# Expert stages of a hybrid block: 19 gathers ahead of the first scatter, and four smaller moves

### What does this kernel compute?

```python
xf = x.reshape(-1, Cc)                                   # 2048 tokens of 128
logits = jax.nn.relu(xf @ Wr1 + br1) @ Wr2 + br2         # 8 experts
gates = jax.nn.softmax(logits, axis=-1)
tg, ti = jax.lax.top_k(gates, K)                         # K = 2
tg = jax.nn.softmax(tg / K, axis=-1)
out = jax.nn.silu(xf @ Ws1 + bs1) @ Ws2 + bs2            # shared part, width 512
for e in range(E):
    h = jax.nn.silu(xf @ We1[e] + be1[e]) @ We2[e] + be2[e]
    w = jnp.sum(tg * (ti == e), axis=-1)
    out = out + w[:, None] * h
x = x + out
```

### What does the change do?

Gathers 16, 17 and 18 are queued ahead of the first scatter, and each later gather stands three places earlier among the scatters. The conversion of the addresses (`trow`) is written ahead of two additions of shared chunks and most of the block table. Layer 2 of shared chunk 2 writes bank 7 and that of chunk 3 bank 6 (before: 4 and 5), the addition of chunk 2 to X moves from ahead of the blocks to behind block 8, and layer 1 of chunk 3 from blocks 1 to 4 to blocks 12 to 15. The SiLU table is loaded behind the normalized rows and their transposed copies. The diff, cut:

```diff
-        NB, UB, WR = NQ + NE - 1, 16, 4
+        NB, UB, WR, AHEAD = NQ + NE - 1, 16, 4, 3
+        LAST = 3 * WR
...
+        def sum_bank(c):
+            return bank[(4, 5, 7, 6)[c]]
...
             ln_root(a, ln_set(ln, NCH - 1))
-            table(ACT.Silu)
             for c in (range(0, NCH, 2) if k else (NCH - 1,)):
                 ln_rows(a, ln, c, f["st"])
             for c in range(NCH):
                 a.wait_ge(f["tr"], c + 1 + k * RUN["tr"])
                 nc.scalar.activation(xT[:, cols(c)], bank[XB[c]][:], ACT.Copy).then_inc(f["xt"], 1)
+            table(ACT.Silu)
...
-                if 1 <= n <= NI:
-                    shared(NCH - 1, n - 1)
+                if LAST <= n < LAST + NI:
+                    shared(NCH - 1, n - LAST)
...
             for n in range(UB):
                 gather(n)
+            for n in range(UB, UB + AHEAD):
+                gather(n)
             for n in range(NQ):
                 scatter(n)
-                if n + UB < NQ:
-                    gather(n + UB)
+                if n + UB + AHEAD < NQ:
+                    gather(n + UB + AHEAD)
...
-            add_shared(0)
-            add_shared(1)
             nc.vector.tensor_copy(coef[:, 0, :], cnt[:]).then_inc(f["g"], 1)
...
             then(nc.vector.tensor_scalar(endb[:], endb[:], float(3 << 22), None, ALU.add))
+            v.wait_ge(f["ic"], (k + 1) * RUN["ic"])
+            nc.vector.tensor_scalar(trow[:], bank[6][:, 0:NQ], -1.0, 0.0, ALU.add, ALU.max).then_inc(f["tr_i"], 1)
+
+            add_shared(0)
+            add_shared(1)
             then(nc.vector.tensor_scalar(endb[:], endb[:], float(3 << 22), NQ - 1.0, ALU.subtract, ALU.min))
...
-
-            v.wait_ge(f["ic"], (k + 1) * RUN["ic"])
-            nc.vector.tensor_scalar(trow[:], bank[6][:, 0:NQ], -1.0, 0.0, ALU.add, ALU.max).then_inc(f["tr_i"], 1)
...
-            add_shared(2)
...
                 if n + WR - 1 < NB:
                     weights(n + WR - 1)
+                if n == 2 * WR:
+                    add_shared(2)
...
                 for b in bs:
+                    if c == NCH - 1 and b == 1:
+                        pe.wait_ge(f["x"], NCH - 1 + k * RUN["x"])
...
                 if c == NCH - 1:
-                    pe.wait_ge(f["by"], (k + 1) * RUN["by"])
-                elif c >= 2:
-                    pe.wait_ge(f["x"], c - 1 + k * RUN["x"])
+                    pe.wait_ge(f["tr_i"], (k + 1) * RUN["tr_i"])
...
-            pe.wait_ge(f["x"], 3 + k * RUN["x"])
+            pe.wait_ge(f["x"], 2 + k * RUN["x"])
...
-                if 1 <= n <= NI:
-                    shared1(NCH - 1, (n - 1,))
+                if LAST <= n < LAST + NI:
+                    shared1(NCH - 1, (n - LAST,))
```

More of the change, by code:

```diff
@@ L561, in add_shared @@
                 v.wait_ge(f["l2"], c + 1 + k * RUN["l2"])
-                nc.vector.tensor_tensor(X[:, chunk(c), :], bank[4 + c % 2][:].rearrange("p (n c) -> p n c", c=C),
+                nc.vector.tensor_tensor(X[:, chunk(c), :], sum_bank(c)[:].rearrange("p (n c) -> p n c", c=C),
                                         X[:, chunk(c), :], ALU.add).then_inc(f["x"], 1)
-            add_shared(0)
-            add_shared(1)
             nc.vector.tensor_copy(coef[:, 0, :], cnt[:]).then_inc(f["g"], 1)
@@ L686, in shared2 @@
                 if c == NCH - 1:
-                    pe.wait_ge(f["by"], (k + 1) * RUN["by"])
-                elif c >= 2:
-                    pe.wait_ge(f["x"], c - 1 + k * RUN["x"])
+                    pe.wait_ge(f["tr_i"], (k + 1) * RUN["tr_i"])
                 for n in range(CT):
                     for b in range(NI):
-                        last = nc.tensor.matmul(bank[4 + c % 2][:, n * C:(n + 1) * C],
+                        last = nc.tensor.matmul(sum_bank(c)[:, n * C:(n + 1) * C],
                                                 hsT[c % 2][:, b, n * P:(n + 1) * P], w2[:, b, :],
```

### What did one profiled run look like?

How to read it: one execution, slowest core, us unless ns; L and a number is a source line. 1 busy time by engine, 2 the same in 40 slices (tenths; PEclk the granted TensorE clock), 3 DMA queues, 4 the chain that set the end, 5 groups by cost and what they waited for, 6 DMA issues and landing times.

```text
span 772.8 us, 14364 instructions
## 1 busy us (share of the span) xinstructions
PE 659.2 (85%) x4481; PEld 459.2 (59%) x4493; DVE 538.8 (70%) x1293; ACT 484.4 (63%) x1217; POOL 391.4 (51%) x388
## 2 busy tenths in 40 slices
PE   4895897997997977989988599999999959899891
PEld 2453443544444424779987376667666636799791
DVE  4585798897997993845544678777767747645455
ACT  4758887795895865247655356766666552376560
POOL 4905799788787882074775121022221001547770
PEclk9996799998999998999999589999999979999996
DMA  7800000000000002011112200000000020111115
GB/s 173 247 1 0 1 0 1 0 1 1 1 0 2 0 1 110 1 49 33 52 53 64 84 1 2 1 2 2 1 2 1 2 83 27 32 35 50 52 50 170
DMA packets 24850, 26.84 MB, mean 35 GB/s; under 512 B 5605, under 2 KB 17434, under 8 KB 24778
## 3 DMA queue, kind: packets, MB, share of 16 engines
q1 hardware_dynamic: 20458, 17.29, 7.5%
q0 software_dynamic: 4320, 8.64, 3.8%
HBM read 16.48 MB, written 9.44 MB: 34 GB/s over the span
## 4 chain that ended last, share of the span: by engine, by line
PE 44%; DVE 15%; DMA 3%; issue 2%; ACT 2%; POOL 1%; DVEq 0%; SPq 0%; POOLq 0%
PE banks L753 8%; PE banks L762 8%; PE banks L1093 7%; PE banks L1126 3%; PE banks L1819 3%; PE banks L1107 3%; PE banks L1098 2%; DMA arena<-results 1%; DVE X L657 1%; PE banks L681 1%; DMA arena<-rows_x,trow 1%; DVE arena L556 1%; DVE conv L1610 1%; DVE st_six L280 1%; PE banks L1114 1%
## 5 line engine op out<-in xcount | busy, mean ns | idle before, releaser
L1308 POOL TENSOR_TENSOR conv<-conv,bcr 128x512 f32<-128x512 f32 x128 | 160.2, 1276 | 31.3 <-DVE conv L1610 29.2
L1610 DVE TENSOR_TENSOR_SCAN conv<-decay,banks 128x512 f32<-128x512 f32 x128 | 149.4, 1202 | 18.3 <-PE banks L1819 8.9
L1819 PE MATMUL banks<-conv,ident 128*128 128x512 f32 x256 | 142.8, 641 | 15.3 <-DVE xnT L1617 10.5
L853 ACT ACTIVATE arena<-banks,ngm 128x128 f32<-128x128 f32 (+1 forms) x256 | 86.6, 422 | 69.4 <-DVE ngm L923 69.4
L449 POOL DMA_INDIRECT arena<-rows_x,trow x64 | 63.6, 993 | 65.1 <-DVE trow L580 46.2
L418 ACT ACTIVATE conv<-banks,arena 128x128 f32<-128x128 f32 x240 | 68.4, 368 | 38.3 <-PE banks L753 37.4
L1434 ACT ACTIVATE decay<-arena,Am 128x510 f32<-128x510 f32 x128 | 84.7, 711 | 0.3 <-DVE Am L1633 0.3
L762 PE MATMUL banks<-we,conv 128*128 (+1 forms) x624 | 84.1, 278 | 0.7 <-ACT conv L418 0.7
L455 POOL DMA_INDIRECT results<-arena,trow x64 | 65.2, 1020 | 36.2 <-DVE arena L610 18.1
L1023 POOL TENSOR_SCALAR arena<-arena,own 128x256 f32<-128x256 f32 x28 | 25.3, 920 | 111.0 <-ACT arena L879 111.0
L762 PEld LDWEIGHTS banks<-we,conv 128*128 128x128 f32 x624 | 77.2, 194 | 1.2 <-ACT conv L418 1.1
(11 more groups left out here) (255 smaller groups left out, 1246.0 us busy)
## 6 DMA issues: line engine op xcount, KB each, us to landing
rows_x<-D SPq DMA_DIRECT2D x16, 256.0 KB, 2.4
arena<-results SPq DMA_DIRECT2D x8, 512.0 KB, 6.9
we<-in_L_ffn_We SPq DMA_DIRECT2D x1, 2048.0 KB
we<-in_L_ffn_We SPq DMA_DIRECT2D x8, 256.0 KB
X<-in_L_attn_a_x SPq DMA_DIRECT2D x4, 256.0 KB, 3.7
arena<-rows_x,trow POOLq DMA_INDIRECT x64, 2.6
results<-arena,trow POOLq DMA_INDIRECT x64, 2.3
out<-X SPq DMA_DIRECT2D x4, 256.0 KB, 2.3
```

The costliest lines, as they stand in the source:

```text
L853: last = nc.scalar.activation(PR[:, t % 2, j, at:at + kw], score_bank(t, j)[:, at:at + kw], ACT.Exp, bias=ngm[:, t % 2, h, qt, w:w + 1])
L1308: nc.gpsimd.tensor_tensor(hst[:, u, :], hst[:, u, :], Csb[:, i % 2, :], ALU.mult).then_inc(m3_hc, 1)
L1610: nc.vector.tensor_tensor_scan(hst[:, u, :], decay[:, u, :, :].rearrange("p b t -> p (b t)"), src[:], 0.0, ALU.mult, ALU.add).then_inc(m3_ ...
L1819: nc.tensor.matmul(bank[4 + h][:], ident[:], hst[:, u, :], start=(m == 0 and u < 2), stop=(m == NP - 1 and u >= 2)).then_inc(m3_ns, 1)
```

### How long did it take before?

| quantity | value |
|---|---|
| time, median of 3 runs | 774.4 us (771.52 to 775.38) |
| the profiled execution: its time, its span | 774.61 us, 772.8 us |
| TensorE, matmuls busy | 659.2 us (85%) |
| VectorE busy | 538.8 us (70%) |
| ScalarE busy | 484.4 us (63%) |
| GpSimd busy | 391.4 us (51%) |
| gathers, `L449` | 64, mean 993 ns |
| scatters, `L455` | 64, mean 1020 ns |
| layer 1 of a block, `L753` on the chain that ended last | 8% of the span |
| layer 2 of a block, `L762` on that chain | 8% of the span |

### What was expected?

The prediction took TensorE to set the expert stages' pace, 1.895 us a block, stalled by GpSimd's 2.66 us pairs. Terms 5.3 + 1.2 + 1.0 = 7.5 us a stage, 15 for two, gave 759.5 us, range 754 to 767.

### What happened to the run time?

Run time went down by 1.5%.

The kernel after takes 762.2 us (median of 4 runs, 760.39 to 762.91) against 773.9 us before in the same comparison (771.52 to 775.38): ratio 0.9848, 95% interval 0.9817 to 0.9879. The profiled execution took 762.58 us with a span of 760.8 us, 12.0 us less than before.

The account below looks back on a forecast made before the run.

Parts of the forecast that it names:

- The stall, 5.3 us a stage: Expert stages' late blocks: three more gathers in GpSimd's idle time leave 13 pairs and remove TensorE's stall, 5.3 us a stage.
- 1.2 us for addresses and no wait: Stage start: addresses skip 1.28 us of additions, TensorE's 0.95 us wait goes, expert list about 0.7 later; 1.2 us net.
- 1.0 us for the table: Between norm root and rows: the 1.28 us SiLU table load moves behind the rows, which start about 1.0 us earlier.
- 1.28 and 0.95 less 0.7: Stage start, us: additions ahead of the addresses, TensorE's wait for the third addition, less the delay of VectorE's expert list.
- 15 us for two stages: Both expert stages: 5.3 + 1.2 + 1.0 = 7.5 us each, 15 us for two, giving 759.5 us.
- The other side: End of expert stages: scatters caused the stall, GpSimd's 2.66 us pairs still hold the end, later list costs 0.7; about 776 us.

### Why the gain was 12 us and not 15

**Main cause.** GpSimd's queue held the expert blocks up: 16 gathers, idle until the first scatter was ready, and from there a scatter with each gather at 2.66 us a pair, slower than TensorE's 1.895 us a block. The change ends that stall: nine late blocks take 17.12 us in the first stage, 22.51 before, and 17.06 in the second, 22.23 before. With the order of the gathers and the place of the shared chunk put back and the rest of the change kept, the stall was back (5.5 and 5.3 us), the expert stages became 9.9 us longer (271.2 against 261.2 us, of which 1.2 us are a fall of the clock at the start of the stage, told below) and the kernel took 768.2 us instead of 762.2. The 6.5 us by which these stages were still shorter than before the change go with the moves at their start (addresses, table), which were not tried one by one.

**The stall, 5.3 us a stage: right.** The prediction said that three gathers more fit into GpSimd's idle time and that this removes the stall. On the kernel before, the three gathers alone did so (nine blocks in 17.28 us, both stages 11.3 us shorter). Its dates held too: first scatter near 351 us (349.03), last gather near 384 (382.55), last scatter near 409 (409.98, 0.78 us behind VectorE's last result). What it did not say is that the late shared chunk by itself ends over half of the stall: with the gathers and the chunk both put back the first stage lost 5.5 us, with the gathers alone put back 2.1 us (nine blocks in 19.18 us), and both stages were only 3.3 us longer than after the change. Between these two kernels only the chunk's place differs, and the first scatter came 56.7 and 53.4 us after the norm root (60.2 before the change, where the start had not been moved either).

**The start, 1.2 us for addresses and no wait, 1.0 us for the table: right in size.** From norm root to addresses the first stage took 31.23 us before and 29.0 to 29.2 in four of the five kernels that had these moves, that is 2.0 to 2.2 us for the table and the address order together, against 2.2 forecast. (The forecast's own terms for the addresses, 1.28 and 0.95 less 0.7, make 1.5 and not 1.2.) In the profiled kernel after, the fifth, it was 27.84: TensorE's granted clock stayed at 1.00 from 296 to 304 us, where the kernel before had 0.79. The other four had 0.75 to 0.79 there, so this extra 1.3 us is not owed to the moves; it was luck of that execution. In the second stage the first gather came 34.1 us after the root before, and 31.0 to 31.9 in all five. The table load itself is 1.28 us in the traces, with the next activation 0.01 us behind it. The Trainium skill ("ScalarE: Activation LUTs", section "What ACT_TABLE_LOAD costs") gives about 1283 ns for the load, with which the trace agrees, and about 1380 ns of drain beside it, which shows on this chain neither ahead of the load nor behind it. From norm root to the first normalized row it was 1.72 us before and 0.74 after, so moving the load brought the rows forward by 0.98 us.

**The step that failed: 15 us for two stages, taken off 774.4 with all else as it was.** The stages came near the 15: 16.4 us between the two profiled kernels, of which 1.3 are the luck with the clock, and 14.1 us between the two kernels with dead matmuls (below). What was missing is a term for the stage between them: the attention got 4.5 us longer. TensorE idles about 10 us between the last shared chunk and the attention; its granted clock falls to 0.50 and rises again only well into the attention. Before the change the attention's first 18.8 us lay at that level, after it the first 27.4 us: TensorE resumed 8.6 us earlier, and the clock came back at the same instant in both traces, about 450.4 us. Half of 8.6 us is 4.3. That the clock carries the 4.5 us was shown by holding it: with dead matmuls (their result is not read) in the gap, 12 without the change and 15 with it, the granted clock stayed at 1.00 until 2 to 4 us before the end of the attention, the attention took 194.9 us without the change and 194.3 with it, and the change was worth 15.2 us (768.8 against 753.6). That an earlier start of the attention must keep the clock low for longer was not shown, and one trace speaks against it: with the gathers alone put back TensorE resumed 0.2 us later than after the change (423.19 us), the clock came back at 441.6 us, and the attention took 199.1 us.

**The other side did not come.** The prediction's way to a slower time was that the scatters and not the gathers hold the end. Each of the five scatters ahead of the last stood idle 0.7 to 0.8 us until VectorE's result was there, and the last one started 0.78 us behind VectorE's last result, as before the change (0.77), so GpSimd did not hold the end.

**Open.** Why the clock came back after about 18 us in some traces and after 27 in others. Without dead matmuls it was 17.4 to 18.8 us in three (the kernel before, and the kernel after with the gathers, or gathers and chunk, put back: attention 198.9 to 199.3 us) and 27.3 to 27.4 in two (the kernel after, and the kernel before with only the gathers moved: 203.7 us). Each kernel has one trace. The mean granted clock of every execution is on record: 0.930 to 0.933 in all eight of the two kernels with 27 us, and 0.935 to 0.941 in 17 of 18 of the kernel before. That would fit a side that goes with the kernel, but not always: the eighteenth was at 0.932 (777.12 us), and so was one of six with gathers and chunk put back (772.67 us, the others 767.05 to 768.85 at 0.936 to 0.940). A mean over the execution does not say where the clock was low, so this is not shown. Nor is it shown why the kernel with the gathers put back has the median of the whole change: its four executions lie 3.5 us apart, at 0.935 to 0.944. The Trainium skill ("TensorE: Matmul & The Clock Gate", Part 1) says that the point at which the clock rises varies from run to run of one kernel, with the phase that the clock gate is in when the kernel starts. The traces here, with 17.4 to 27.4 us at the lower level ahead of the rise in the same attention, agree that work done alone does not fix that point.

### What carries over to other kernels?

An engine that issues transfers for two purposes is a queue with a rate: compare the time of a pair with the consumer's step (2.66 against 1.895 us here), and if it is longer, spend the idle time ahead of the pairs on work that can go early. Before summing a gain, look at what follows the stage: where TensorE idles long enough for its clock to fall, a part of the gain can be lost in the work behind the gap (the same attention took 194 to 204 us here, by the time that it spent at the lower clock). Undoing one of two moves that relieve the same queue shows little; undo both.

### What did the hardware show that was not expected?

TensorE's clock stayed at the 1.2 GHz level through 21.7 us of nearly gapless work (428.6 to 450.3 us after the change: scores with 32 rows, transposes and small products). Holding it up with matmuls that compute nothing made the unchanged kernel 5.4 us faster (768.8 us against a median of 774.2), and the changed one 8.6 us (753.6 against 762.2). And 1.50 us of idle time behind the dead matmuls, where it was 0.44 or 0.38 us in the two that held, went with another fall of 10 us; that this gap caused it was not tried alone, since the run that held the clock on the changed kernel also shortened a second gap, from 1.35 to 0.49 us.
